# Second attention: x split into two fp16 halves before TensorE turns it, instead of after

## The chip, the cores and the metric

One core of one Trainium2 chip runs the whole kernel. Its engines are TensorE (PE, with PEld for its weight loads), VectorE (DVE), ScalarE (ACT), GpSimd (POOL) and SyncE (SP, which here only issues DMAs). The metric is device time of one execution in microseconds; the time of a version is the median of its runs.

## What is computed

A sequence `x` of 8 x 512 x 512 (fp32) goes through two layers, each a cross-attention and a feed-forward network, each on the layer-normalised x and added back:

```python
x = x + L0_xattn(layernorm(x), ctx, ...)   # 16 heads of 64
x = x + L0_ffn(layernorm(x), ...)
x = x + L1_xattn(layernorm(x), ctx, ...)   # 16 heads of 32: the "second attention"
x = x + L1_ffn(layernorm(x), ...)

def L1_xattn(x, context, mask, Wq, Wk, Wv, Wo):
    q, k, v = heads(x @ Wq), heads(context @ Wk), heads(context @ Wv)  # 77 keys
    scores = where(mask, q @ k.T * scale, -max)
    return merge(softmax(scores) @ v) @ Wo
```

## The kernel before

The kernel runs stage after stage (first attention, first FFN, second attention, second FFN) with a meeting of all engines and a preparation of weights between them. All of x stays in SBUF (`x_sb`, 32 tiles of 128 x 512). To get the precision of fp32 from fp16 matmuls, each operand is held as two fp16 halves, a high one and a low one (the rest), and a product is three matmul groups: `first3 = ((0, 0), (0, 1), (1, 0))`.

`attention(L, D, w, mask)` serves both attentions, L = 0 and L = 1. Its work runs in turns `it` = -1 to 8, one per sequence, each of 8 units `n`. A unit `u` is half of the heads for one tile `t` of 128 rows. `products(it, n)` gives the list of products of each unit, and every engine's program walks the same list, so the order within each engine is fixed by this list:

- `S` (scores, L590): TensorE multiplies, VectorE adds the mask (L731) and takes the maximum (L736), GpSimd subtracts it (L828), ScalarE takes the exponential (L694);
- `T` (L601): TensorE turns e, ScalarE copies the high half (L699), VectorE the low half (L741);
- `PV` (L616): TensorE multiplies with v, VectorE divides (L754, L760);
- `o` (L626): TensorE turns o, ScalarE copies the high half (L685), VectorE the low half (L786); `wo` (L635): the output projection, added to x by VectorE (L795);
- for the *next* sequence: `x0` to `x3` (L541) turn the four normalised tiles of x; ScalarE copies the high half out of PSUM (L669), VectorE takes the low half (L768); then `v` (L574), `q` (L551, L672, L771) and `k` (L562, L676, L776).

For L = 1 the order on TensorE is, with what each list adds around S, T and PV:

```python
before_t = {0: ["wo"], 1: ["x2"], 2: ["wo"], 3: ["q0"], 4: ["wo"], 5: ["q1"], 6: ["wo"], 7: ["q3"]}
after_t = {0: ["o", "x0"], 2: ["o"], 4: ["o"], 5: ["q2"], 6: ["o"]}
after_pv = {0: ["x1"], 1: ["x3"], 2: ["v0"], 3: ["k0"]}
```

In unit n, S is of unit n, T of the unit before and PV of the one before that. The items x, q, k, v, o and wo share a ring of three PSUM banks (`RING`, `room`): an item may start when the one three items earlier has been taken out (`f_free`).

The normalised x is made by ScalarE: `norm.normalise` (L420) writes x times rstd plus an offset in fp32 into one of two slots `norm.xn[t % 2]`. Tiles 0 and 1 of sequence it + 2 are made at the end of unit 7 of turn it; tile t + 2 follows right behind ScalarE's copy of turned tile t. The statistics come from VectorE (L370, L375) at unit 5, the rstd and offset from GpSimd (L390 to L414) behind them.

## Time and profile before

| | |
|---|---|
| median of 3 runs | 2439.48 us (2439.32 to 2441.8) |
| profiled execution: its time, its span | 2441.17 us, 2439.1 us |
| mean granted TensorE clock | 0.931 |
| busy over the span | PE 1979.0 us, DVE 1641.7, ACT 1051.5, POOL 588.3 |
| second attention with its preparation | from about 1385 to about 1835 us of the span |

The span is the time from the first to the last instruction of the profiled execution. A busy share over the whole span is a mean over four stages with different limits, so the rows below are of the second attention, by stretches and by single turns of its loop.

### The profile page before, as it was taken

To read this page: it belongs to the slowest core of one execution; us is meant where nothing else is said; L and a number is where in the kernel's file an instruction comes from. 1 tells how busy PE (TensorE), PEld (TensorE's weight loads), DVE (VectorE), ACT (ScalarE), POOL (GpSimd) and SP (SyncE) were. 2 spreads that over 40 slices of the span, in tenths; PEclk is the share of its full clock that TensorE was granted. 3 is DMA by queue.
4 is the path that set the end of the run, shared out by engine and by line. 5 is a ranking of instruction groups with operands and counts; after the bars stand their busy time and mean duration, and the time that the engine had idled before them with its cause. 6 is when DMAs were issued, how large, how long until landed. Compare 5 with 4: busy or idle time off the path is not lost. (4 is left out here: it accounts for less than half of the span.)

```text
span 2439.1 us, 35696 instructions
## 1 busy us (share of the span) xinstructions
PE 1979.0 (81%) x13832; PEld 1112.3 (46%) x13832; DVE 1641.7 (67%) x2560; ACT 1051.5 (43%) x1578; POOL 588.3 (24%) x553
## 2 busy tenths in 40 slices
PE   2689998989997499999999669999991777777776
PEld 2355565556564344444444246666660333333332
DVE  6456566656565645554443468888886699999997
ACT  2233333343333433333322244445545766666562
POOL 0122122212220010000110012222220366555662
PEclk9989999999997699999999879999996799999997
DMA  7000000000011100000000020000000000000000
GB/s 278 1 1 1 1 1 1 1 1 1 1 70 72 44 1 0 0 0 0 0 0 0 19 104 1 1 1 1 2 1 35 1 1 17 17 17 17 17 17 35
DMA packets 22261, 47.77 MB, mean 20 GB/s; under 512 B 4464, under 2 KB 4592, under 8 KB 20720
## 3 DMA queue, kind: packets, MB, share of 16 engines
q1 hardware_dynamic: 22144, 46.10, 5.2%
q8 instruction: 87, 1.43, 0.2%
q14 instruction: 30, 0.25, 0.0%
HBM read 37.71 MB, written 8.39 MB: 19 GB/s over the span
## 5 line engine op out<-in xcount | busy, mean ns | idle before, releaser
L828 POOL TENSOR_TENSOR work_mem<-work_mem 128x616 f32<-128x616 f32 x128 | 155.6, 1215 | 708.7 <-DVE work_mem L736 708.7
L551 PE MATMUL psum<-work_mem,w_mem 128*128 128x512 f16 x1152 | 283.2, 399 | 39.9 <-DVE work_mem L768 16.4
L635 PE MATMUL psum<-w_mem,work_mem 128*128 128x512 f16 x1152 | 267.6, 388 | 2.8 <-DVE work_mem L786 2.8
L1517 PE MATMUL psum<-work_mem,w_mem 128*128 128x512 f16 x1024 | 251.6, 397 | 6.8 <-DVE work_mem L1683 5.7
L699 ACT ACTIVATE work_mem<-psum 77x1024 f16<-77x1024 f32 x128 | 130.5, 1019 | 281.8 <-PE psum L601 281.7
L1162 PE MATMUL psum<-w_mem,work_mem 128*128 128x512 f16 x1024 | 232.0, 389 | 17.1 <-DVE work_mem L1223 17.1
L1148 PE MATMUL psum<-work_mem,w_mem 128*128 128x512 f16 x1024 | 241.9, 379 | 0.0
L1505 PE MATMUL psum<-w_mem 128*128 128x512 f16 x512 | 139.4, 398 | 111.8 <-DVE w_mem L1653 98.7
L741 DVE TENSOR_TENSOR work_mem<-psum,work_mem 77x1024 f16<-77x1024 f32 x128 | 155.7, 1216 | 63.1 <-ACT work_mem L699 63.1
L551 PEld LDWEIGHTS psum<-work_mem,w_mem 128*128 128x128 f16 x1152 | 113.9, 102 | 177.7 <-issue 24.1
L1747 POOL TENSOR_TENSOR work_mem<-work_mem 128x512 f32<-128x512 f32 x120 | 164.9, 1399 | 120.1 <-DVE work_mem L1646 120.1
L635 PEld LDWEIGHTS psum<-w_mem,work_mem 128*128 128x128 f16 x1152 | 114.0, 100 | 133.2 <-issue 11.3
L1517 PEld LDWEIGHTS psum<-work_mem,w_mem 128*128 128x128 f16 x1024 | 103.9, 102 | 138.7 <-issue 21.7
L1162 PEld LDWEIGHTS psum<-w_mem,work_mem 128*128 128x128 f16 x1024 | 101.7, 100 | 142.8 <-DVE work_mem L1223 15.8
L1231 DVE TENSOR_TENSOR work_mem<-psum,w_mem 128x512 f32<-128x512 f32 x32 | 22.1, 691 | 197.9 <-PE psum L1162 197.9
L1148 PEld LDWEIGHTS psum<-work_mem,w_mem 128*128 128x128 f16 x1024 | 100.2, 98 | 120.3
L694 ACT ACTIVATE work_mem<-work_mem,consts 128x616 f32<-128x616 f32 x128 | 102.7, 802 | 113.5 <-POOL work_mem L828 113.4
L771 DVE SCALAR_TENSOR_TENSOR work_mem<-psum,consts,work_mem 128x512 f16<-128x512 f32 x96 | 71.9, 749 | 114.6 <-ACT work_mem L672 114.5
L1248 POOL TENSOR_TENSOR x_sb<-x_sb,work_mem 128x512 f32 (+1 forms) x32 | 40.5, 1265 | 442.8 <-DVE work_mem L1231 442.8
L672 ACT ACTIVATE work_mem<-psum,consts 128x512 f16<-128x512 f32 x96 | 65.8, 686 | 185.5 <-PE psum L551 185.5
L590 PE MATMUL psum<-work_mem 128*128 128x154 f16 (+1 forms) x1152 | 128.4, 257 | 16.0 <-DVE work_mem L771 10.9
L601 PE MATMUL psum<-id,work_mem 128*77 128x128 f32 x1024 | 135.0, 275 | 4.8 <-DVE work_mem L741 4.4
(235 smaller groups left out, 3613.9 us busy)
## 6 DMA issues: line engine op xcount, KB each, us to landing
x_sb<-in_x SPq DMA_DIRECT2D x8, 1024.0 KB, 14.3
out_x<-x_sb SPq DMA_DIRECT2D x8, 1024.0 KB, 4.3
w_mem<-in_w_fc SPq DMA_DIRECT2D x1, 4096.0 KB, 14.7
work_mem<-in_w_proj SPq DMA_DIRECT2D x1, 4096.0 KB, 13.0
work_mem<-in_w2T SPq DMA_DIRECT2D x4, 1024.0 KB, 10.3
work_mem<-in_L_wkv SPq DMA_DIRECT2D x1, 3072.0 KB, 14.2
w_mem<-in_w1T SPq DMA_DIRECT2D x3, 1024.0 KB, 7.1
work_mem<-in_L_wq SPq DMA_DIRECT2D x1, 2048.0 KB, 7.7
```

The costliest lines, as they stand in the source:

```text
L551: last = pe.matmul(psum[:, bank(p), :], wq[:, wi, k, j * P:(j + 1) * P], xT[:, xi, k, :], start=(n == 0), stop=(n == 3 * KC - 1))
L590: last = pe.matmul(psum[:, bk, gi * HPG * NKEY:(gi + 1) * HPG * NKEY], q[:, b % 2, qi, g, t * P:(t + 1) * P], kbd[:, b % 2, ki, g, :, :].r ...
L601: last = pe.transpose(psum[0:NKEY, 2 + h // 4, (h % 4) * P:(h % 4 + 1) * P], e[:, g0 % 2, h, :], id32[:])
L635: last = pe.matmul(psum[:, bank(p), :], oT[:, t % 2, oi, c, :], wo[:, wi, c, :], start=(n == 0), stop=(n == 3 * OC - 1))
L699: act.activation(eT[0:NKEY, g0 % 2, 0].rearrange("p h n -> p (h n)"), psum[0:NKEY, 2:4, :].rearrange("p a n -> p (a n)"), ACT.Copy).then_i ...
L741: dve.tensor_tensor(eT[0:NKEY, g0 % 2, 1].rearrange("p h n -> p (h n)"), psum[0:NKEY, 2:4, :].rearrange("p a n -> p (a n)"), eT[0:NKEY, g0 ...
L828: pool.tensor_tensor(e[:, g0 % 2], e[:, g0 % 2], mx[:, g0 % 2].unsqueeze(2).to_broadcast([P, 8, NKEY]), ALU.subtract).then_inc(less, 1)
L1148: pe.matmul(bank, w["fcT"][:, n % KC, m * P:(m + 1) * P], xT[:, n // KC, n % KC, :], start=(n == 0), stop=False)
L1162: last = pe.matmul(psum[:, 6 + t % 2, :], h[:, i, m, t * P:(t + 1) * P], w["projT"][:, m, :], start=(m == 0 and i == 0), stop=(m == MH - 1 ...
L1505: ins = pe.matmul(psum[:, FB + t % 2, :], hq[:, m, t * P:(t + 1) * P], w["w2"][:, m, :], start=(m == 0), stop=(m == MH - 1))
L1517: last = pe.matmul(psum[:, m % FB, :], w["w1"][:, n % KC, m * P:(m + 1) * P], xT[:, n, :], start=(n == 0), stop=(n == 2 * KC - 1))
L1747: pool.tensor_tensor(y[:, m, :], y[:, m, :], s_b, ALU.mult).then_inc(scaled, 1)
```

## The change

For L = 1 alone, the split into two fp16 halves comes before the turning. ScalarE normalises a tile of x twice: to fp32 (`norm.xn`, as before) and, with the same bias and scale, to fp16 (`x16[:, t % 2, 0]`, semaphore `x_hi`). GpSimd subtracts the second from the first into `x16[:, t % 2, 1]` (`x_lo`). TensorE turns both halves with eight fp16 transposes into one PSUM bank, and ScalarE copies all 1024 columns to `xT` at once (`x_free`), where VectorE's low-half copy (L768) is left out. `x16` lies in a free part of `w_mem`. The bookkeeping of free banks is changed to count x apart. On GpSimd the new subtraction `x_less_hi` stands, for tiles 2 and 3, behind the maximum's subtraction (L828) of units 0 and 1, and for tiles 0 and 1 of sequence it + 2 behind that of unit 7.

```diff
--- before.py
+++ after.py
@@ -436,9 +436,9 @@
         offset_steps = sem("norm_offsets")
         zero4 = ctx.enter_context(nc.sbuf_tensor("zero4", [P, NT], F32))
         ATT = ("s_full", "s_free", "max", "less", "exp", "t_full", "t_hi", "t_free", "pv_full", "reciprocal", "pv_free",
-               "f_full", "f_hi", "f_free", "bo_added")
+               "f_full", "f_hi", "f_free", "bo_added", "x_hi", "x_lo", "x_free")
         att_sems = {n: sem(f"att_{n}") for n in ATT}
-        att_done = {"units": 0, "items": 0, "splits": 0, "bo": 0}
+        att_done = {"units": 0, "items": 0, "splits": 0, "bo": 0, "frees": 0}
         att_last = {}
 
         def at_least(eng, s, n):
@@ -463,10 +463,14 @@
             eT = s.cut([2, 2, 8, P], F16)
             mx, rinv = s.cut([2, 8], F32), s.cut([2, 8], F32)
             o = s.cut([2, 4, P], F32)
+            if L == 1:
+                spare = weights()
+                spare.at = 2 * (4 * KC * DM + 4 * CC * DM) + 3 * KC * HID
+                x16 = spare.cut([2, 2, DM], F16)
             oT = s.cut([2, 2, OC, P], F16)
             assert s.at <= (WORK_BYTES - TAIL0 if L == 0 else ATT1_END), s.at
             (s_full, s_free, smax, less, sexp, t_full, t_hi, t_free, pv_full, rec, pv_free, f_full, f_hi, f_free,
-             bo_added) = (att_sems[n] for n in ATT)
+             bo_added, x_hi, x_lo, x_free) = (att_sems[n] for n in ATT)
             cleared = sem(f"att{L}_cleared")
             wq, wkv, wo = w["wq"], w["wkv"], w["wo"]
             first3 = ((0, 0), (0, 1), (1, 0))
@@ -514,16 +518,20 @@
 
             turns = range(-1, NSEQ + 1)
             RING = 2 if L == 0 else 3
-            item, split = {}, {}
+            item, split, free, at_item = {}, {}, {}, {}
             for it in turns:
                 for n in range(NU):
                     for p in products(it, n):
                         if p[0] in "xqkvo" or p[0] == "wo":
                             item[p] = att_done["items"] + len(item)
-                        if p[0] in "xqkvo":
+                            at_item[item[p]] = p
+                            if L == 0 or p[0] != "x":
+                                free[p] = att_done["frees"] + len(free)
+                        if p[0] in "xqkvo" and p in free:
                             split[p] = att_done["splits"] + len(split)
             att_done["units"] += NSEQ * NU
             att_done["items"] += len(item)
+            att_done["frees"] += len(free)
             att_done["splits"] += len(split)
             att_last[L] = max(item[p] for p in item if p[0] in "qkv") + 1
 
@@ -531,11 +539,29 @@
                 return 8 - RING + item[p] % RING
 
             def tensor(pe):
+                def freed(p):
+
+                    if p in free:
+                        at_least(pe, f_free, free[p] + 1)
+                    else:
+                        at_least(pe, x_free, p[1] * NT + p[2] + 1)
+
                 def room(p):
-                    at_least(pe, f_free, item[p] - RING + 1)
+                    if item[p] - RING in at_item:
+                        freed(at_item[item[p] - RING])
+                    elif L == 1:
+                        at_least(pe, f_free, att_done["frees"] - len(free))
 
                 def turn_x(p, b, t):
                     room(p)
+                    if L == 1:
+                        pe.wait_ge(x_lo, b * NT + t + 1)
+                        for i in range(2):
+                            for k in range(KC):
+                                last = pe.transpose(bank16(bank(p))[:, i * KC + k, :],
+                                                    x16[:, t % 2, i, k * P:(k + 1) * P], id16[:])
+                        last.then_inc(f_full, 1)
+                        return
                     norm.wait_normalised(pe, b, t)
                     for k in range(KC):
                         last = pe.transpose(psum[:, bank(p), k * P:(k + 1) * P], norm.xn[:, t % 2, k * P:(k + 1) * P],
@@ -543,7 +569,7 @@
                     last.then_inc(f_full, 1)
 
                 def queries(p, b, j):
-                    at_least(pe, f_free, item["x", b, NT - 1] + 1)
+                    freed(("x", b, NT - 1))
                     room(p)
                     n = 0
                     for wi, xi in first3:
@@ -581,7 +607,7 @@
                     g0 = U0 + b * NU + u
                     t, hf = u // 2, u % 2
                     if u == 0:
-                        at_least(pe, f_free, max(item[p] for p in item if p[0] in "qk" and p[1] == b) + 1)
+                        at_least(pe, f_free, max(free[p] for p in free if p[0] in "qk" and p[1] == b) + 1)
                     at_least(pe, s_free, g0)
                     for bk in range(2):
                         for gi in range(GPB):
@@ -605,7 +631,7 @@
                 def values(b, u):
                     g0 = U0 + b * NU + u
                     if u == 0:
-                        at_least(pe, f_free, max(item[p] for p in item if p[0] == "v" and p[1] == b) + 1)
+                        at_least(pe, f_free, max(free[p] for p in free if p[0] == "v" and p[1] == b) + 1)
                     at_least(pe, pv_free, g0)
                     pe.wait_ge(t_free, g0 + 1)
                     for h in range(8):
@@ -627,7 +653,7 @@
                     last.then_inc(f_full, 1)
 
                 def project(p, b, t):
-                    at_least(pe, f_free, item["o", b, 2 * t + 1 if L == 0 else t] + 1)
+                    freed(("o", b, 2 * t + 1 if L == 0 else t))
                     room(p)
                     n = 0
                     for wi, oi in first3:
@@ -661,10 +687,22 @@
                                 project(p, b, i)
 
             def scalar(act):
+                def split_x(b, t):
+                    norm.normalise(act, b, t)
+                    if L == 1:
+                        act.activation(x16[:, t % 2, 0, :], x_sb[:, b * NT + t, :], ACT.Identity,
+                                       bias=norm.offset[:, t:t + 1], scale=norm.rstd[:, t:t + 1]).then_inc(x_hi, 1)
+
                 def item_hi(p):
                     kind, b, i = p
                     act.wait_ge(f_full, item[p] + 1)
                     got = psum[:, bank(p), :]
+                    if kind == "x" and L == 1:
+                        act.activation(xT[:, :, :, i * P:(i + 1) * P],
+                                       bank16(bank(p)).rearrange("p (i k) n -> p i k n", i=2), ACT.Copy).then_inc(x_free, 1)
+                        if i < NT - 2:
+                            split_x(b, i + 2)
+                        return
                     if kind == "x":
                         last = act.activation(xT[:, 0, :, i * P:(i + 1) * P], got.rearrange("p (k n) -> p k n", k=KC),
                                               ACT.Copy)
@@ -699,13 +737,13 @@
                     act.activation(eT[0:NKEY, g0 % 2, 0].rearrange("p h n -> p (h n)"),
                                    psum[0:NKEY, 2:4, :].rearrange("p a n -> p (a n)"), ACT.Copy).then_inc(t_hi, 1)
 
-                norm.normalise(act, 0, 0)
-                norm.normalise(act, 0, 1)
+                split_x(0, 0)
+                split_x(0, 1)
                 for it in turns:
                     for n in range(NU):
                         made = products(it, n)
                         for p in made:
-                            if p in split:
+                            if p in split or p[0] == "x":
                                 item_hi(p)
                             if p[0] == "T":
                                 turned_hi(p[1], p[2])
@@ -714,8 +752,8 @@
                                     if q_[0] == "S":
                                         exponentials(q_[1], q_[2])
                         if n == 7 and it + 2 < NSEQ:
-                            norm.normalise(act, it + 2, 0)
-                            norm.normalise(act, it + 2, 1)
+                            split_x(it + 2, 0)
+                            split_x(it + 2, 1)
 
             def vector(dve):
                 dve.memset(kbd.rearrange("p i a j h k -> p (i a j h k)"), 0.0)
@@ -810,7 +848,7 @@
                                 divide(p[1], p[2])
                             elif p[0] == "wo":
                                 add_to_x(p, p[1], p[2])
-                            else:
+                            elif p in split:
                                 item_lo(p)
                         if n == STATS and it + 2 < NSEQ:
                             if L == 0 and it == -1:
@@ -819,8 +857,20 @@
                             norm.statistics(dve, it + 2)
 
             def gpsimd(pool):
+                def x_less_hi(b, t):
+                    norm.wait_normalised(pool, b, t)
+                    pool.wait_ge(x_hi, b * NT + t + 1)
+                    pool.tensor_tensor(x16[:, t % 2, 1, :], norm.xn[:, t % 2, :], x16[:, t % 2, 0, :],
+                                       ALU.subtract).then_inc(x_lo, 1)
+
                 norm.rstds(pool, 0)
+                if L == 1:
+                    for t in range(NT):
+                        x_less_hi(0, t)
                 norm.rstds(pool, 1)
+                if L == 1:
+                    x_less_hi(1, 0)
+                    x_less_hi(1, 1)
                 for it in range(NSEQ):
                     for n in range(NU):
                         g0 = U0 + it * NU + n
@@ -831,8 +881,13 @@
                         if L == 0 and n < NT:
                             xt = x_sb[:, it * NT + n, :]
                             pool.tensor_tensor(xt, xt, bo_b, ALU.add).then_inc(bo_added, 1)
+                        if L == 1 and it + 1 < NSEQ and n < 2:
+                            x_less_hi(it + 1, n + 2)
                         if n == STATS and it + 2 < NSEQ:
                             norm.rstds(pool, it + 2)
+                        if L == 1 and n == NU - 1 and it + 2 < NSEQ:
+                            x_less_hi(it + 2, 0)
+                            x_less_hi(it + 2, 1)
 
             def nothing(sp):
                 pass
```

## Rows read from the trace of the kernel before

**Rows 1.** Windows, second attention: busy time (instructions) of each engine, granted clock
```profile
1600.00:1650.00 50.00, 46.72 (x469) 31.35 (x467) 40.49 (x69) 24.61 (x36) 11.28 (x12) 0.97 0.01 1
```

**Rows 2.** Waits, second attention: engine, line, releaser, total, times, longest
```profile
PE psum L590 <- DVE work_mem L771: 8.5, 6, 1.4
```

**Rows 3.** Timeline, steady turn: start, length, engine, line, operation, [idle before <- releaser]
```profile
1589.10 1.72 PE L590 MATMUL psum<-work_mem 128*128 128x308 f16 x6 [1.42 <-DVE work_mem L771]
...
1590.43 1.50 ACT L420 ACTIVATE work_mem<-x_sb,work_mem 128x512 f32<-128x512 f32 x2
...
1592.57 1.22 POOL L828 TENSOR_TENSOR work_mem<-work_mem 128x616 f32<-128x616 f32 x1 [2.89 <-DVE work_mem L736]
...
1595.12 1.02 ACT L699 ACTIVATE work_mem<-psum 77x1024 f16<-77x1024 f32 x1 [3.19 <-PE psum L601]
...
1595.36 0.60 PE L541 MATMUL psum<-id,work_mem 128*128 128x128 f32 x4
...
1596.04 0.80 ACT L694 ACTIVATE work_mem<-work_mem,consts 128x616 f32<-128x616 f32 x1
...
1596.88 0.95 PE L590 MATMUL psum<-work_mem 128*128 128x308 f16 x6
1597.22 0.58 ACT L669 ACTIVATE work_mem<-psum 128x512 f16<-128x512 f32 x1
...
1597.70 0.81 ACT L420 ACTIVATE work_mem<-x_sb,work_mem 128x512 f32<-128x512 f32 x1
...
1598.65 0.63 PE L541 MATMUL psum<-id,work_mem 128*128 128x128 f32 x4 [0.82 <-DVE work_mem L768]
...
1600.60 0.64 PE L541 MATMUL psum<-id,work_mem 128*128 128x128 f32 x4
...
1640.26 1.72 PE L590 MATMUL psum<-work_mem 128*128 128x308 f16 x6 [1.42 <-DVE work_mem L771]
```

**Rows 4.** Groups of instructions, second attention: count, busy us, mean ns
```profile
L768 DVE TENSOR_TENSOR work_mem<-psum,work_mem 128x512 f16<-128x512 f32 x28 | 19.1, 683 | 5.4 <-ACT work_mem L669 5.3
```

**Rows 5.** Timeline of the same turn, k copies
```profile
1614.63 1.72 ACT L676 ACTIVATE work_mem<-psum 32x308 f16<-32x308 f32 x4 [0.15 <-PE psum L562]
...
1616.39 1.95 DVE L776 TENSOR_TENSOR work_mem<-psum,work_mem 32x308 f16<-32x308 f32 x4 [0.78 <-ACT work_mem L676]
```

**Rows 6.** Last stage: timeline (L1483), groups (L1561), one line's ns min/median/max (L1739)
```profile
2003.66 0.39 PE L1483 MATMUL psum<-id,w_mem 128*128 128x128 f16 x4
...
2003.89 0.39 PE L1483 MATMUL psum<-id,work_mem 128*128 128x128 f16 x4
...
L1561 ACT ACTIVATE work_mem<-psum 128x1024 f16<-128x1024 f16 x32 | 31.0, 1012 | 1.2 <-PE psum L1483 1.1
...
L1739 POOL TENSOR_TENSOR work_mem<-work_mem,w_mem x32: 1149/1332/1616, 1889.3 to 2333.0; 128x512 f16<-128x512 f32 x32
```

**Rows 7.** One line's instructions, second attention: ns min/median/max
```profile
L828 POOL TENSOR_TENSOR work_mem<-work_mem x64: 1214/1215/1217, 1441.9 to 1826.9; 128x616 f32<-128x616 f32 x64
```

**Rows 8.** Timeline, turn -1 and turn 0
```profile
1415.56 1.52 ACT L420 ACTIVATE work_mem<-x_sb,work_mem 128x512 f32<-128x512 f32 x2 [14.23 <-POOL work_mem L414]
...
1421.15 4.04 PE L574 MATMUL psum<-w_mem,ctxT 128*77 128x512 f16 x9
...
1440.49 1.52 ACT L420 ACTIVATE work_mem<-x_sb,work_mem 128x512 f32<-128x512 f32 x2 [2.95 <-POOL work_mem L414]
...
1445.31 1.09 PE L541 MATMUL psum<-id,work_mem 128*128 128x128 f32 x4 [0.54 <-DVE work_mem L768]
...
1450.47 1.10 PE L601 MATMUL psum<-id,work_mem 128*77 128x128 f32 x8 [0.67 <-DVE work_mem L741]
```

**Rows 9.** Windows of 1 us: granted clock is the number behind POOL's
```profile
1442.00:1443.00 1.00, 0.92 (x5) 0.85 (x5) 0.00 (x0) 0.01 (x1) 1.00 (x1) 0.56 0.00 0
1448.00:1449.00 1.00, 1.00 (x7) 0.86 (x6) 0.51 (x1) 0.85 (x1) 1.00 (x1) 0.53 0.00 0
1592.00:1593.00 1.00, 1.00 (x6) 0.37 (x5) 0.49 (x1) 0.00 (x0) 0.43 (x1) 0.85 0.00 0
```

## The prediction

> **What bounds the kernel now.** I read the windows first: in the second attention TensorE is busy 46.72 of 50 us, VectorE 40.49, ScalarE 24.61, GpSimd 11.28 [rows 1]. ScalarE and GpSimd look free and VectorE near full, so the question is *when* in a turn each is free. Second, the waits of the stage: TensorE's are small, the largest 8.5 us for S (L590) behind the low half of q (L771) [rows 2]. Third, the timeline of one steady turn (S(0) starts at 1589.10 and again at 1640.26: 51.16 us) [rows 3]. TensorE runs in a fixed order around the x tiles: T(7), o, x0 (1595.36), PV, x1, S(1) (1596.88 to 1597.83), x2 (1598.65), T(0), PV, x3 (1600.60). In all of that it idles once, 0.82 us ahead of x2. The row names L768 as releaser, but x2's bank needs only o's release (three banks in the ring), while the normalisation of tile 2 (L420, 1597.70 plus 0.81) ends at 1598.51, 0.14 before x2. So **x2 already waits for the chain x0, ScalarE's copy, ScalarE's normalisation**: the one chain that the change lengthens has no slack.
>
> **Removed.** VectorE's x copy, 4 a sequence at 683 ns [rows 4], 2.7 us a turn. It is worth something only where TensorE waits for VectorE because of it. TensorE's other waits for VectorE come late in the turn, and the chain behind them starts at k0: ScalarE's k copies at 1614.63 wait for TensorE, VectorE then idles 0.78 us and takes them at 1616.39 [rows 5]. VectorE is caught up there, long after its last x copy. I take 0; the other bound is all of it.
>
> **TensorE.** Eight fp16 transposes replace four fp32 ones. Two groups of four fp16 ones start 0.23 us apart and last 0.39, so eight take 0.62 [rows 6]; four fp32 take 0.60 [rows 3]. Cost 0.
>
> **New prices on the chain x0 to x2.**
> - ScalarE's copy, 1024 wide, fp16 from PSUM: 1.01 us [rows 6]; the next instruction starts 0.92 after a 1024-wide one (1595.12 to 1596.04), 0.48 after a 512-wide one (1597.22 to 1597.70) [rows 3].
> - The second activation, to fp16, isn't in the trace. Upper bound: the same operands with an fp32 result, 0.81; lower: a plain fp16 copy, 0.58 [rows 3]. I take 0.81, as function, bias and scale are the same. The next starts after 0.70 (two take 1.50).
> - GpSimd's subtraction, fp16 from fp32: its like in the last stage takes 1.15 to 1.62 us, median 1.33 [rows 6]. L828, GpSimd's work in this stage, takes 1214 to 1217 ns in all its 64 calls [rows 7], so nothing disturbs GpSimd here; I take the undisturbed 1.15.
> - 0.15 us for each hand-over (the 0.14 above).
>
> **Start of the turn.** ScalarE's splits at the end of n = 7 begin at 1590.43 [rows 3]. hi(0) ends 1591.95, hi(1) 1593.3; GpSimd's lo(0) runs 1592.1 to 1593.25 and lo(1) 1593.45 to 1594.6. **L828 of unit 0 is queued behind both**: it starts at 1594.6, not 1592.57, and ends at 1595.8. That just fits: exp(0) started at 1596.04, behind T(7)'s copy, and can still. x0 was taken at 1595.36 and x1 after it, both behind lo(1): not late. What hides this step is ScalarE's wait for T(7); without that cover exp(0) would be 2 us late.
>
> **x2 and x3.** x0's copy starts at 1597.22 as before, the normalisation of tile 2 at 1598.14, hi(2) runs 1598.84 to 1599.65, lo(2) 1599.8 to 1600.95; x2 at 1601.1 against 1598.65: **2.45 late**, TensorE idle from 1597.83, 3.3 us in place of 0.82. Everything behind x2 on TensorE waits with it. GpSimd then has L828 of unit 1 (1.22) ahead of lo(3), which ends at 1603.3; hi(3), behind x1's copy, ends at 1602.0 and isn't last. x3 at 1603.45 against 1600.60. I take **2.8 a turn** (2.5 to 3.2 with the bounds above). T(1) then finds its inputs ready: its exp(1) and T(0)'s copies end about 2 us ahead of it. Nothing later gives this back: up to k0 TensorE had no waits, and those after it are tied to k0.
>
> **First turns.** Turn -1 has nothing beside it. Splits from 1415.56 [rows 8]: hi(0) 1417.1, lo(0) 1418.4, x0 to 1419.6 (0.62 at full clock; six matmuls of S take 1.72 at the low one against 0.95 [rows 3], so 1.1), copy, normalisation and hi(2) to 1422.2, lo(2) 1423.5, x2 1423.6; x1's copy and hi(3) to 1424.5, lo(3) 1425.8, x3 1425.9 to 1427.0. The v0 matmuls started at 1421.15: **5.8 late**. Turn 0 starts its splits at 1440.49 [rows 8] and x0 waits at once: lo(0) 1443.3, lo(1) 1444.7, L828 1445.9, x0's copy 1446.75, hi(2) 1449.2, lo(2) 1450.5, x2 1450.6 against 1445.31, 5.3; T(1) waited 0.67 of its own at 1450.47, which takes part: **4.6**. Turns 1 to 6 are steady, **6 x 2.8 = 16.8**; turn 7 has no x. Without the clock: 5.8 + 4.6 + 16.8 = 27.2 us.
>
> **Clock.** Once a turn TensorE idles, 1.42 us being the longest gap [rows 3], and S(0) at 1589.10 runs slow (1.72 us, against 0.95 for S(1)); the granted clock is between its levels of 1.2 and 2.4 GHz in the stretch from 1592, 0.85 [rows 9], so it was low for some 3.3 us. Such a stretch does 1.65 us less work. The new gap, 3.3 us, is longer than that one, so I expect a second stretch a turn; x3's own wait (0.4) hides part: **1.2 x 6 = 7.2 us**, between 0 and 2.8 a turn. The first two turns stand low already.
>
> The Trainium skill (TensorE: Matmul & The Clock Gate, Part 1) says that the throttled state is the default and only activity lifts it. By it a fall after the new gap is to be expected, and the rows agree in so far as a shorter gap was followed by one. The same page (Part 4: PE-mode transpose) says that transposes don't count as busy in the same way; x2 and T(0), which follow the gap, are transposes, and by it the low stretch would be the longer one of the rival below.
>
> **Sum.** 27.2 + 7.2 = 34.4 us. The profiled execution has a span of 2439.1 and a time of 2441.17, 1.7 above the median of the runs, 2439.48. 2439.5 + 34.4 = 2473.9, I say **2474** (span 2473.5).
>
> **Rivals.**
> - *The clock holds.* Only the waits are added: 2439.5 + 27.2 = 2467. For it: the 0.82 gap before x2 drew no fall, so where a gap lies may count.
> - *The clock stays low longer.* In turn 0, among x and T transposes, it is low from 1442 to 1448, 6.5 us [rows 9]. Then 3.25 less 0.4 is 2.8 a turn: 27.2 + 16.8 = 44.0, 2483.
> - *Half as late.* ScalarE and GpSimd take their lower bounds, and VectorE, relieved, shortens the waits at the turn's end (L590's 8.5 us in the stage, 1.2 a turn): a steady turn loses 1.3 and the first two 9: 7.8 + 9, 2456.
> - *Hidden.* The chain fits behind TensorE's PV, x1 and S(1): 2439.5. Against it: that work is over at 1597.83, and x2 waits already.
> - *Faster.* VectorE's work is the bound of the turn: then each of the 8 sequences gains its 2.7, 21.9 in all, 2418. It decides only if TensorE's waits behind VectorE begin with the x copies and lo(2) is done by 1598.5. For it: VectorE's 81% and L768 in the waits. Against: VectorE's idle gap at k0, and x2's true releaser.
>
> **How the numbers follow.** Forecast 0.55 (2464 to 2481 alone), clock holds 0.15, long clock 0.14, half as late 0.07, hidden 0.04, faster 0.05. The first three hold 0.84; with the bounds of 2.5 and 3.2 a turn they lie between 2458 and 2488, which is the range. The runs shown spread 0.1%, so 0.2% (4.9 us) is about what can be told from no change. Slower 0.91, same 0.04, faster 0.05.
>
> **What the profile after would show.** TensorE idle about 3.3 us ahead of x2 in each turn, released by GpSimd's new subtraction; that subtraction at 1.15 us, ScalarE's second activation near 0.8, its copy 1.0; steady turns of 55 us in place of 51.16; two low-clock stretches a turn; VectorE 22 us less busy; the other stages unchanged. The forecast is wrong if x2 starts within 1 us of S(1)'s end, if GpSimd's subtraction is far from 1.2 us, or if TensorE's waits at the turn's end disappear.

## The result, and the profile after

The changed kernel takes 2471.39 us (2469.69 to 2472.23, 4 runs), the kernel before beside it 2439.96 us: ratio 1.0128, 95% interval 1.0112 to 1.0144, 31.4 us slower. The profiled execution has a span of 2469.4 us, 30.3 above that of before.

From the page of the changed kernel, the span and the busy time of each engine:

```profile
span 2469.4 us, 36016 instructions
...
PE 1975.3 (80%) x13960; PEld 1116.6 (45%) x13960; DVE 1623.3 (66%) x2528; ACT 1088.1 (44%) x1610; POOL 624.7 (25%) x585
```

VectorE has 18.4 us less to do, ScalarE 36.6 and GpSimd 36.4 more; TensorE's busy time is about the same. Fifty microseconds of a steady turn, from the windows view (columns as in [rows 1]):

```profile
1612.00:1662.00 50.00, 43.02 (x466) 30.22 (x464) 35.48 (x61) 26.66 (x36) 13.72 (x15) 0.97 0.01 1
```

TensorE is busy 43.02 of 50 us, where it was 46.72 [rows 1]. VectorE fell by 5 us in the same stretch, more than its 2.7 us of x copies: it waits more, too. What TensorE waits for, from the waits of the second attention (1430 to 1890); L561 is the transpose of x, L863 GpSimd's new subtraction:

```profile
PE psum L561 <- POOL w_mem L863: 34.7, 9, 4.7
...
PE psum L616 <- DVE work_mem L809: 10.9, 7, 2.4
...
PE psum L616 <- DVE work_mem L769: 5.0, 7, 1.9
```

The waits of S for VectorE (L616, which was L590) are 10.9 and 5.0 us, the first 10.9 in before too over this stretch, so nothing was won there. The new line is the first: 34.7 us behind GpSimd's subtraction. The timeline of a steady turn shows it (columns as in [rows 3]; L420 and L693 are ScalarE's two activations, L701 its 1024-wide copy, L732 the exponential, L878 GpSimd's subtraction of the maximum, which was L828):

```profile
1607.39 0.96 PE L616 MATMUL psum<-work_mem 128*128 128x308 f16 x6 [1.42 <-DVE work_mem L809]
...
1610.37 1.16 POOL L863 TENSOR_TENSOR w_mem<-work_mem,w_mem 128x512 f16<-128x512 f32 x1 [2.39 <-ACT w_mem L693]
...
1611.78 1.16 POOL L863 TENSOR_TENSOR w_mem<-work_mem,w_mem 128x512 f16<-128x512 f32 x1 [0.26 <-ACT w_mem L693]
...
1612.09 0.61 PE L561 MATMUL psum<-id,w_mem 128*128 128x128 f16 x8
...
1612.89 1.22 POOL L878 TENSOR_TENSOR work_mem<-work_mem 128x616 f32<-128x616 f32 x1
...
1614.14 0.81 ACT L732 ACTIVATE work_mem<-work_mem,consts 128x616 f32<-128x616 f32 x1 [1.27 <-POOL work_mem L878]
...
1615.33 1.01 ACT L701 ACTIVATE work_mem<-psum 128x1024 f16<-128x1024 f16 x1
...
1616.24 0.81 ACT L420 ACTIVATE work_mem<-x_sb,work_mem 128x512 f32<-128x512 f32 x1
...
1616.94 0.81 ACT L693 ACTIVATE w_mem<-x_sb,work_mem 128x512 f16<-128x512 f32 x1
...
1617.89 1.15 POOL L863 TENSOR_TENSOR w_mem<-work_mem,w_mem 128x512 f16<-128x512 f32 x1 [3.78 <-ACT w_mem L693]
...
1619.19 1.01 PE L561 MATMUL psum<-id,w_mem 128*128 128x128 f16 x8 [4.65 <-POOL w_mem L863]
...
1619.99 1.93 PE L627 MATMUL psum<-id,work_mem 128*77 128x128 f32 x8
...
1622.45 0.65 PE L561 MATMUL psum<-id,w_mem 128*128 128x128 f16 x8
```

The reader follows it from the top. S(0) starts at 1607.39, and x0 at 1612.09. On GpSimd, L878 of unit 0 (1612.89) stands behind the two subtractions of 1610.37 and 1611.78, and the exponential (1614.14) waits for it. Behind the exponential come x0's copy (1615.33), the normalisation of tile 2 (1616.24), its fp16 activation (1616.94) and GpSimd's subtraction (1617.89 to 1619.04); x2 starts 0.15 later, at 1619.19, and TensorE had been idle for 4.65 us. Then T(0) takes 1.93 us for eight transposes that took 1.10 at full clock [rows 8], as the clock is low. The windows of 1 us around it (the granted clock stands behind GpSimd's busy time):

```profile
1608.00:1609.00 1.00, 1.00 (x7) 0.52 (x6) 0.97 (x4) 0.99 (x2) 0.00 (x0) 1.00 0.00 0
1619.00:1620.00 1.00, 0.81 (x9) 0.84 (x9) 0.00 (x0) 1.00 (x2) 1.00 (x2) 0.58 0.00 0
1622.00:1623.00 1.00, 1.00 (x31) 1.00 (x28) 0.00 (x0) 1.00 (x2) 0.00 (x0) 0.72 0.00 0
```

At S(0) (1608) the clock is at its upper level, where before it was low [rows 3, 9]; at x2 (1619, 0.58) it has fallen, and it comes back within 1622. So **there is still one low stretch a turn, and it has moved** from S(0) to x2. In turns 2 to 6 it is about as long as before. In turn 1 and in turn 0 it is longer:

```profile
1506.00:1507.00 1.00, 0.00 (x0) 0.00 (x0) 0.97 (x4) 1.00 (x2) 0.00 (x0) 0.76 0.00 0
1513.00:1514.00 1.00, 1.00 (x11) 0.87 (x10) 0.84 (x1) 1.00 (x3) 0.00 (x0) 0.83 0.00 0
```

```profile
1448.00:1449.00 1.00, 0.00 (x0) 0.00 (x0) 0.31 (x1) 1.00 (x2) 0.39 (x1) 0.74 0.00 0
1462.00:1463.00 1.00, 1.00 (x9) 0.95 (x9) 0.85 (x2) 0.35 (x1) 0.00 (x0) 0.93 0.00 0
```

Between the two windows of each pair the granted clock is 0.50 throughout. In turn 1 the clock falls in 1506, while TensorE idles ahead of x2 (1509.33), and is back in 1513, 6.8 us later; in turn 0 it is low from 1448 to 1462, where before it was low from 1442 to 1448 [rows 9].

The k copies, which answer to [rows 5], stand as before: in the turn shown ScalarE's idles 0.15 us behind TensorE, and VectorE's 0.78 us behind ScalarE's.

The first turns, answering to [rows 8]:

```profile
1416.71 0.81 ACT L420 ACTIVATE work_mem<-x_sb,work_mem 128x512 f32<-128x512 f32 x1 [14.23 <-POOL work_mem L414]
...
1427.71 3.94 PE L600 MATMUL psum<-w_mem,ctxT 128*77 128x512 f16 x9
...
1456.95 1.01 PE L561 MATMUL psum<-id,w_mem 128*128 128x128 f16 x8 [3.08 <-POOL w_mem L863]
...
1462.05 1.13 PE L627 MATMUL psum<-id,work_mem 128*77 128x128 f32 x8
```

The splits start at 1416.71, 1.15 us later than before: that much had come from the stages ahead of this one, which aren't changed. The prices of the new instructions, by line (ns min/median/max):

```profile
L863 POOL TENSOR_TENSOR w_mem<-work_mem,w_mem x32: 1151/1154/1162, 1418.4 to 1784.4; 128x512 f16<-128x512 f32 x32
```

```profile
L693 ACT ACTIVATE w_mem<-x_sb,work_mem x32: 797/801/810, 1417.4 to 1783.4; 128x512 f16<-128x512 f32 x32
```

```profile
L701 ACT ACTIVATE work_mem<-psum x32: 1003/1013/1024, 1420.7 to 1787.7; 128x1024 f16<-128x1024 f16 x32
```

Steady turns, from one x0 to the next, last 54.7 us (1612.09 to 1666.83) against 51.2. The difference of 3.56 us splits, to within 0.02, by the starts of both timelines:

| piece | before [rows 3] | after | difference |
|---|---|---|---|
| S(0) to x0 | 6.26 | 4.70 | -1.56 |
| x0 to x2 | 3.29 | 7.10 | +3.81 |
| x2 to x3 | 1.95 | 3.26 | +1.31 |
| x3 to the next S(0) | 39.66 | 39.68 | +0.02 |

### The profile page after: what moved, and what is told of

It reads as the page before. It is cut to its first block and busy times, and to the rows that moved or that the text cites. A ratio compares the mean times of both kernels' runs of the same rounds, so it can differ in the third digit from the quotient of the medians.

```text
span 2469.4 us, 36016 instructions
## 1 busy us (share of the span) xinstructions
PE 1975.3 (80%) x13960; PEld 1116.6 (45%) x13960; DVE 1623.3 (66%) x2528; ACT 1088.1 (44%) x1610; POOL 624.7 (25%) x585
## 5 line engine op out<-in xcount | busy, mean ns | idle before, releaser
L878 POOL TENSOR_TENSOR work_mem<-work_mem 128x616 f32<-128x616 f32 x128 | 155.6, 1216 | 659.2 <-DVE work_mem L774 659.2
L661 PE MATMUL psum<-w_mem,work_mem 128*128 128x512 f16 x1152 | 260.6, 381 | 2.8 <-DVE work_mem L824 2.8
L1217 PE MATMUL psum<-w_mem,work_mem 128*128 128x512 f16 x1024 | 233.6, 391 | 17.1 <-DVE work_mem L1278 17.1
L779 DVE TENSOR_TENSOR work_mem<-psum,work_mem 77x1024 f16<-77x1024 f32 x128 | 155.8, 1217 | 103.2 <-ACT work_mem L737 103.2
L732 ACT ACTIVATE work_mem<-work_mem,consts 128x616 f32<-128x616 f32 x128 | 102.6, 802 | 109.6 <-POOL work_mem L878 109.6
L627 PE MATMUL psum<-id,work_mem 128*77 128x128 f32 x1024 | 140.5, 282 | 4.1 <-DVE work_mem L779 3.8
L616 PE MATMUL psum<-work_mem 128*128 128x154 f16 (+1 forms) x1152 | 124.5, 253 | 16.8 <-DVE work_mem L809 10.9
```

Source lines behind the costliest of these rows:

```text
L616: last = pe.matmul(psum[:, bk, gi * HPG * NKEY:(gi + 1) * HPG * NKEY], q[:, b % 2, qi, g, t * P:(t + 1) * P], kbd[:, b % 2, ki, g, :, :].r ...
L627: last = pe.transpose(psum[0:NKEY, 2 + h // 4, (h % 4) * P:(h % 4 + 1) * P], e[:, g0 % 2, h, :], id32[:])
L661: last = pe.matmul(psum[:, bank(p), :], oT[:, t % 2, oi, c, :], wo[:, wi, c, :], start=(n == 0), stop=(n == 3 * OC - 1))
L779: dve.tensor_tensor(eT[0:NKEY, g0 % 2, 1].rearrange("p h n -> p (h n)"), psum[0:NKEY, 2:4, :].rearrange("p a n -> p (a n)"), eT[0:NKEY, g0 ...
L878: pool.tensor_tensor(e[:, g0 % 2], e[:, g0 % 2], mx[:, g0 % 2].unsqueeze(2).to_broadcast([P, 8, NKEY]), ALU.subtract).then_inc(less, 1)
L1217: last = pe.matmul(psum[:, 6 + t % 2, :], h[:, i, m, t * P:(t + 1) * P], w["projT"][:, m, :], start=(m == 0 and i == 0), stop=(m == MH - 1 ...
```

## The experiments

All are timed against runs of the kernel before on the same chip. "Turn" is the distance of two x0 starts in the trace, as the mean of the five distances from turn 1 to turn 6. By this measure the kernel before has 51.2 and the changed one 54.8 (55.0 for the first distance).

| run | time us | before beside it | ratio, 95% interval | turn us | x0 to x2 |
|---|---|---|---|---|---|
| split_first | 2465.39 | 2440.27 | 1.0100, 1.0083 to 1.0117 | 53.3 | 4.81 or 6.19 |
| before_norm_first | 2440.76 | 2440.27 | 0.9998, 0.9988 to 1.0008 | 51.2 | 2.81 |
| no_low_half | 2454.05 | 2440.27 | 1.0057, 1.0037 to 1.0077 | 51.3 (52.1, then 51.1) | 4.42 |
| before_no_copy | 2440.84 | 2440.27 | 1.0000, 0.9990 to 1.0009 | 51.3 | 3.29 |
| x_later | 2460.31 | 2439.85 | 1.0080, 1.0064 to 1.0097 | 51.3 and 54.3 in turn | 7.4 or 8.8 |
| before_x_later | 2440.32 | 2439.85 | 1.0000, 0.9991 to 1.0010 | 51.3 | 8.60 |
| x_later_split_first | 2461.01 | 2439.85 | 1.0087, 1.0070 to 1.0104 | 51.3 and 54.3 in turn | 7.4 or 8.8 |
| fill_gap | 2467.83 | 2439.85 | 1.0112, 1.0095 to 1.0129 | 54.0 | 5.77 or 7.16 |
| second_activation_twice | 2479.76 | 2440.00 | 1.0169, 1.0152 to 1.0186 | 56.1 | 6.42 or 7.80 |
| before_stats_early | 2434.39 | 2440.00 | 0.9973, 0.9964 to 0.9983 | 50.5 | 3.29 |
| after_stats_early | 2465.35 | 2440.00 | 1.0107, 1.0090 to 1.0124 | 54.2 | 7.10 |
| before_stats_4 | 2430.33 | 2440.99 | 0.9951, 0.9937 to 0.9964 | 49.64 | 3.29 |

**split_first**: the copy out of the chain.

```diff
 if kind == "x" and L == 1:
+    if i < NT - 2:
+        split_x(b, i + 2)
     act.activation(xT[:, :, :, i * P:(i + 1) * P], ..., ACT.Copy).then_inc(x_free, 1)
-    if i < NT - 2:
-        split_x(b, i + 2)
```

> The changed kernel with one swap on ScalarE: behind turned tile 0 or 1 it first makes the two activations of tile 2 or 3 and only then copies the turned tile out. Theory (the chain from x0 over ScalarE and GpSimd to x2 holds TensorE up): the copy's 0.92 us leave the chain, x2 starts about 0.9 us earlier in the turn, the steady turn falls from 54.7 to between 53.2 and 53.8, and with turns -1 and 0 the time falls by 8 to 12 us, to about 2461. Rival (the time goes to ScalarE's added work as such, wherever it stands): no change from 2471, as ScalarE does the same work, or slower by some us, as the copies and their banks come 1.5 us later.

It is 6.0 us faster than the changed kernel, below the 8 to 12 expected, but the chain answers as the theory has it and the rival doesn't: x2 comes 6.19 us behind x0 in place of 7.10, so 0.91 less, in turns of one sort. In the others it comes after 4.81: there the clock is low at S(0), T(7) is later, and GpSimd's queue is hidden again. The turn of 53.3 is within the expected 53.2 to 53.8.

**before_norm_first**: the same swap in the kernel before, to find x2's true releaser.

```diff
-if kind == "x" and i < NT - 2: norm.normalise(act, b, i + 2)   # behind the copy
+if kind == "x" and L == 1 and i < NT - 2: norm.normalise(act, b, i + 2)   # ahead of it
```

> The kernel before with the same swap in the second attention: ScalarE normalises tile 2 or 3 first and then copies the high half of the turned tile 0 or 1. Theory (x2 waits for the normalisation, though the trace names VectorE's copy L768): x2 starts 0.4 to 0.5 us earlier in each turn, the time falls by 3 to 4 us, to about 2436. Rival (L768 is the true releaser): L768 comes 0.7 us later and so does x2, slower by 4 to 6 us, about 2445.

The timeline of one turn (L420 normalises, L671 copies the high half of x, L770 is VectorE's low half, which was L768; x0 at 1594.06, x2 at 1596.87):

```profile
1594.06 0.60 PE L541 MATMUL psum<-id,work_mem 128*128 128x128 f32 x4
...
1595.92 0.80 ACT L420 ACTIVATE work_mem<-x_sb,work_mem 128x512 f32<-128x512 f32 x1
...
1596.63 0.58 ACT L671 ACTIVATE work_mem<-psum 128x512 f16<-128x512 f32 x1
...
1596.87 0.63 PE L541 MATMUL psum<-id,work_mem 128*128 128x128 f32 x4 [0.34 <-DVE work_mem L788]
...
1597.24 0.69 DVE L770 TENSOR_TENSOR work_mem<-psum,work_mem 128x512 f16<-128x512 f32 x1 [0.49 <-ACT work_mem L671]
```

x2 starts 0.15 us behind the end of the normalisation and 0.37 us *before* L770 starts. So L768 cannot have been its releaser, and x2 comes 2.81 us behind x0 in place of 3.29, as the theory said. This run alone doesn't show that the normalisation is the releaser: VectorE's low half of o (L788, the row's name), which frees x2's bank, ends 0.12 us before x2 here. The run before_no_copy, below, separates the two. The time didn't fall by the 3 to 4 us: x3 follows 5.12 behind x0 in place of 5.24, so only 0.12 of the 0.48 is left there, and the turn is no shorter. Four of its five distances are 51.4 to 51.6; the fifth, 50.0, has no low stretch.

**no_low_half**: GpSimd out of the chain.

```diff
-pool.tensor_tensor(x16[:, t % 2, 1, :], norm.xn[:, t % 2, :], x16[:, t % 2, 0, :],
-                   ALU.subtract).then_inc(x_lo, 1)
-pe.wait_ge(x_lo, b * NT + t + 1)
+pe.wait_ge(x_hi, b * NT + t + 1)
```

> The changed kernel without GpSimd's subtraction in the second attention: the low half of x is left out (zeros in its place, turned as before), and TensorE waits for ScalarE's second activation. Theory: 1.15 us and a hand-over leave the chain, and L828's counterpart is no longer queued behind two subtractions, so that x2 starts about 2.7 us earlier; with the gap down to 2 us the low-clock stretch costs less; steady turn 50.8 to 51.8 in place of 54.7, time 2442 to 2450. Rival (ScalarE's longer work is the cause, GpSimd lies beside it): 2461 to 2471.

```profile
1606.31 0.61 PE L562 MATMUL psum<-id,w_mem 128*128 128x128 f16 x8
...
1609.78 0.81 ACT L694 ACTIVATE w_mem<-x_sb,work_mem 128x512 f16<-128x512 f32 x1
...
1610.73 0.61 PE L562 MATMUL psum<-id,w_mem 128*128 128x128 f16 x8 [1.98 <-ACT w_mem L694]
```

(x0, the fp16 activation of tile 2, x2.) x2 comes 4.42 us behind x0, 2.68 earlier than in the changed kernel, against an expected 2.7; the turn is 51.1 from turn 2 on, within the expected 50.8 to 51.8, and there is no low stretch in it (turn 1, of 52.1, has one). The time of 2454 lies above the expected range by 4; the splits of turn -1 start at 1423.99 here, 7.3 us later than in the changed kernel, as GpSimd's steps for the rstd, which stand behind the writing of the zeros, begin at 1422.00 in place of 1414.72. Without that it would be about 2447, an estimate. ScalarE's longer work, which this kernel keeps, has a price all the same: x2 comes 4.42 us behind x0 where before it came after 3.29, and x3 follows it after 2.32 in place of 1.95, 1.5 us together. The turn is as long as before only because the low stretch at S(0), worth 1.56 us, isn't there.

**before_no_copy**: what VectorE's copies were worth.

```diff
-last = dve.tensor_tensor(xT[:, 1, :, i * P:(i + 1) * P], got[all 128 columns], ...)
+last = dve.tensor_tensor(xT[:, 1, :, i * P:i * P + 4], got[4 columns of each block], ...)
```

> The kernel before with VectorE's low-half copy of x in the second attention cut to 4 of 128 columns of each block (the rest of the low half is left out, zeros). It measures what the VectorE work removed by the change is worth by itself. Theory: nothing, 2438 to 2442, the steady turn stays at 51.16. Rival (VectorE's work bounds the turn): 8 x 2 to 2.7 us less, about 2420.

```profile
1596.63 0.63 PE L542 MATMUL psum<-id,work_mem 128*128 128x128 f32 x4 [0.83 <-ACT work_mem L420]
```

Nothing, to 0.1%. This takes VectorE's copy from 0.68 us to 0.17, three quarters of what the change takes off it, and that had no price. The row is x2: with VectorE's copy over long before, it comes 3.29 us behind x0 and 0.83 us idle as in the kernel before, now named for ScalarE's normalisation (L420), whose end is 0.15 us ahead of it. So the normalisation was the releaser of x2.

**x_later** and its control **before_x_later**: another place for x2 and x3.

```diff
-before_t = {0: ["wo"], 1: ["x2"], 2: ["wo"], ...}
-after_t = {0: ["o", "x0"], 2: ["o"], ...}
-after_pv = {0: ["x1"], 1: ["x3"], 2: ["v0"], 3: ["k0"]}
+before_t = {0: ["wo"], 1: [], 2: ["wo", "x2"], ...}
+after_t = {0: ["o", "x0"], 2: ["o", "x3"], ...}
+after_pv = {0: ["x1"], 2: ["v0"], 3: ["k0"]}
```

> The changed kernel with x2 and x3 later in the second attention's order on all engines: x2 behind wo of unit 2 and x3 behind o of unit 2, ahead of v0, in place of two places in unit 1. No engine's work changes. Theory (the loss of a steady turn is the wait for a chain that is too long for its place): T(0), PV, S(2) and wo, some 4.8 us, now lie in the gap, x2 and x3 find their halves ready, the steady turn falls from 54.7 to between 50.5 and 51.5, the time to between 2443 and 2451. Rival (ScalarE and GpSimd are short of time as a whole in the first units): the wait moves along to x2's new place or to T(1), turn above 53, time above 2460.

> The kernel before with the same later places of x2 and x3, as the control of the run above. Theory: it has 0.82 us of wait ahead of x2 to win in a turn, so 0 to 0.8 us a turn: 2434 to 2441. If it won several us a turn, the gain of the run above would be that of the order and not of the hidden chain.

The changed kernel gains 11.1 us by it and the kernel before nothing, so the gain is that of the hidden chain. It is half of what was expected: the time lies above the theory's 2443 to 2451 and just in the rival's range (above 2460). The waits say where the rest is (same columns as above; L627 is T, L779 the low half of T, L833 the addition that frees wo's bank):

```profile
PE psum L627 <- DVE work_mem L779: 9.4, 11, 2.5
...
PE psum L561 <- DVE x_sb L833: 7.4, 6, 1.2
...
PE psum L561 <- POOL w_mem L863: 4.3, 3, 3.3
```

The wait for GpSimd fell from 34.7 to 4.3 us, in three places of turn 0. In its place T waits 9.4 us for VectorE's low half of the T before, which had 2.2 in the changed kernel (ScalarE copies T(0) only behind the split of tile 3), and x3 waits 7.4 us for wo's bank. The rival had the first of these; the second is this order's own fault. Of the distances, 51.3 and 54.3 in turn, the longer ones have a low stretch at S(0) and the shorter ones have none.

**x_later_split_first**: both at once.

> Both at once on the changed kernel: later places of x2 and x3, and ScalarE's split of the next tile ahead of the copy of the turned one. Theory: in the steady turns the chain is hidden already, so nothing more there; in turns -1 and 0, which have little to hide it, 0.9 us each: 2 us below the run with the later places alone. Rival (the two gains add up in every turn): 8 us or more below it.

No gain over x_later at all, where 2 us were expected: 0.7 us the other way, within the spread. x2 came 0.9 us earlier in turn -1 (4.01 behind x0 in place of 4.92), without effect on the time. The two gains don't add, which is what gains on one chain would do.

**fill_gap**: TensorE kept busy in its gap.

```diff
+if b > 0 and t == 2:
+    for _ in range(14):
+        pe.matmul(psum[:, bank(p), :], wq[:, 0, 0, 0:P], wkv[:, 0, 0, 0:512], start=True, stop=True)
 pe.wait_ge(x_lo, b * NT + t + 1)
```

> The changed kernel with 14 extra matmuls of 512 columns (about 3.0 us at full clock, their result is overwritten) on TensorE in its gap of 4.6 us ahead of x2, in every turn but turn -1. Nothing waits less or more; only the engine isn't idle. Theory (the low-clock stretch behind the gap costs 1.3 us between x2 and x3): x2 stays 7.1 us behind x0, x3 follows it after 2 us in place of 3.2, the steady turn falls to between 53.2 and 53.8, also if the low stretch goes back to the turn's end, where it hides part of GpSimd's queue; time 2462 to 2467. Rival (the clock costs nothing, as the engine would wait anyway): 54.7 and 2471, or more by the extra matmuls.

TensorE in one turn (L560 the extra matmuls, L565 x0, x2 and x3, L631 T):

```profile
1719.14 0.61 PE L565 MATMUL psum<-id,w_mem 128*128 128x128 f16 x8
...
1723.27 3.19 PE L560 MATMUL psum<-w_mem 128*128 128x512 f16 x14 [1.68 <-DVE work_mem L828]
1726.30 0.61 PE L565 MATMUL psum<-id,w_mem 128*128 128x128 f16 x8
1726.75 1.05 PE L631 MATMUL psum<-id,work_mem 128*77 128x128 f32 x8
...
1728.57 0.61 PE L565 MATMUL psum<-id,w_mem 128*128 128x128 f16 x8 [0.17 <-POOL w_mem L867]
```

With 3.19 us of matmuls that serve nothing, x2 comes 7.16 us behind x0 as before and T(0) takes 1.05 us in place of 1.93; x3 follows x2 after 2.27 in place of 3.26. The kernel is 3.6 us *faster* than the changed one, in which TensorE rests; by the ratios to before it is 3.4 us, and the two intervals just overlap, so the trace is the better evidence. Between the two x0 of turns 5 and 6, where no low stretch falls, the turn lasts 53.8 us in place of 54.7. So the low clock behind the gap costs about 1 us a turn. In three of the six turns the low stretch is back at S(0), with x2 5.77 behind x0; with them the mean turn is 54.0 and the time 2467.83, both a little above the expected 53.2 to 53.8 and 2462 to 2467.

**second_activation_twice**: a dose on the chain.

```diff
 if L == 1:
+    if t >= 2: act.activation(junk16, x_sb[:, b * NT + t, :], ACT.Identity, ...)
     act.activation(x16[:, t % 2, 0, :], x_sb[:, b * NT + t, :], ACT.Identity, ...)
```

> The changed kernel with one more activation of the same size and operands on ScalarE (into a scratch tile) between the two of tiles 2 and 3, in each of the 8 sequences: the suspected chain longer by 0.70 us, nothing removed. Theory: x2 starts 0.7 us later behind x0 (7.8 in place of 7.1), the steady turn is 0.7 to 1.4 us longer, the time 6 to 11 us longer: 2477 to 2482. Rival (ScalarE has slack there): 2471.

```profile
1617.20 0.61 PE L563 MATMUL psum<-id,w_mem 128*128 128x128 f16 x8
...
1622.05 0.81 ACT L698 ACTIVATE work_mem<-x_sb,work_mem 128x512 f16<-128x512 f32 x1
...
1622.75 0.81 ACT L700 ACTIVATE w_mem<-x_sb,work_mem 128x512 f16<-128x512 f32 x1
...
1623.70 1.15 POOL L870 TENSOR_TENSOR w_mem<-work_mem,w_mem 128x512 f16<-128x512 f32 x1 [4.49 <-ACT w_mem L700]
...
1625.00 1.01 PE L563 MATMUL psum<-id,w_mem 128*128 128x128 f16 x8 [5.36 <-POOL w_mem L870]
```

(x0; the extra activation, L698; the fp16 one; GpSimd's subtraction; x2.) 0.70 us more on ScalarE is 0.70 us more from x0 to x2, and 8.4 us on the time, in the expected range: 1.05 us a sequence. The chain has no slack between x0 and x2. The part above 0.70 goes with the clock: in four of the six steady turns the low stretch at x2 lasts 6 to 7 us (1512 to 1518, 1566 to 1573, 1679 to 1686, 1734 to 1740), and in turns 1 and 2, where x2 comes 6.42 behind x0, there is one at S(0) as well.

**before_stats_early**, **after_stats_early** and **before_stats_4**: what the waits late in the turn hang on.

```diff
-STATS = 3 if L == 0 else 5
+STATS = 3 if L == 0 else 2    # 4 in before_stats_4
```

> The kernel before with the statistics of x for the sequence after the next (VectorE's 2.7 us block and GpSimd's rstd behind it) at unit 2 of the second attention's turn in place of unit 5. It tests what the waits late in the turn hang on, of which the prediction said that they are tied to k0 and give nothing. Theory now (they hang on VectorE's block at unit 5): waits of 0.43, 0.60 and 1.42 us and the low-clock stretch behind them go in part, 1 to 4 us a turn, time 2412 to 2433. Rival (tied to k0's chain whatever stands behind it): 2438 to 2441, or slower if the block holds S(4) up.

> The changed kernel with the same move of the statistics. If the waits late in the turn and the wait for x2 are two separate costs, the difference between this and the run before it stays near that of the two kernels, 31 us, or 28 to 40 as the low-clock stretch is paid in one and not in the other. If the changed kernel could now use VectorE's relief, the difference would shrink below 20 us.

> The kernel before with the statistics at unit 4 in place of 5 (the run at unit 2 left one wait of 2.06 us ahead of S(5) in place of three that sum to 2.45). Theory (the waits late in the turn are VectorE's total work between k0 and q3, with the block among it or ahead of it): the wait moves to S(6) or S(7) and stays near 2 us, turn 50.8 to 51.3, time 2432 to 2439. Rival (a place exists where the block costs nothing): turn below 50, time below 2429.

At unit 2 the block gives 5.6 us to the kernel before, a turn of 50.5: less than the theory's 1 to 4 us a turn, and the time of 2434.39 lies 1.4 above its range and below the rival's. It gives 6.0 to the changed kernel; the difference of the two is 31.0 us, in the expected 28 to 40, so the two costs are separate. At unit 4 it gives 10.7 us: **2430.33 us, the fastest of all**, ratio 0.9951. The turn of 49.64 is what the rival had (below 50), not the theory (50.8 to 51.3); the time is below the theory's 2432 and 1.3 above the rival's 2429. But the cause is not the rival's either. Its timeline (VectorE's statistics L370, TensorE's two long waits of the turn behind VectorE, and wo, L635):

```profile
1618.11 2.46 DVE L370 BATCH_NORM_STATS2 work_mem<-x_sb 128x6 f32<-128x512 f32 x4
...
1627.02 0.63 PE L626 MATMUL psum<-id,work_mem 128*128 128x128 f32 x4 [0.86 <-DVE work_mem L760]
...
1634.57 0.96 PE L590 MATMUL psum<-work_mem 128*128 128x308 f16 x6 [1.43 <-DVE work_mem L771]
...
1635.37 2.75 PE L635 MATMUL psum<-w_mem,work_mem 128*128 128x512 f16 x12
```

TensorE's waits sum to 0.86 + 1.43 = 2.29 us, hardly less than the 0.43 + 0.60 + 1.42 of before. But wo behind S(0) takes 2.75 us here, S(0) 0.96 in place of 1.72: no low stretch follows, in any of the steady turns. Of the gain of 1.54 us a turn 0.16 is that of the waits; the rest is the clock's.

## Why the prediction was right, and where it was not

The time lay in the range and 2.6 us below the forecast. Point by point:

- **x2 waits for ScalarE's chain already**: right; before_norm_first shows that L768 is not the releaser, before_no_copy that the normalisation is, and second_activation_twice that the longer chain has no slack.
- **VectorE's relief is worth nothing**: right (before_no_copy, 0.0%). Of the waits late in the turn the prediction said that nothing later gives time back since they are tied to k0. For this change that held, as x3 to the next S(0) takes 39.66 and 39.68 us; but tied to k0 alone they are not, as the place of VectorE's statistics moves them (before_stats_4).
- **The prices**: GpSimd's subtraction 1.15 us predicted, 1.154 measured, undisturbed in all 32 calls; the second activation 0.81, 0.801; the copy 1.01, 1.013; eight transposes 0.62, 0.61. VectorE is 18.4 us less busy; 22 were predicted.
- **The queue on GpSimd ahead of L828**: the prediction costed it at nothing because ScalarE's wait for T(7) hides it, and named 2 us as the price if that cover went. The cover went: S(0) and wo run at full clock now, T(7) is 1.56 us earlier, and the exponential waits 1.27 us for GpSimd. Little of the time changes by it, as the same 1.56 us were won ahead.
- **x2 late**: 2.45 predicted, 2.25 measured from S(0) on (11.80 in place of 9.55). TensorE's gap ahead of it is 4.65 us where 3.3 were predicted, since TensorE gets there sooner at full clock and the chain doesn't.
- **A second low-clock stretch a turn**: wrong. This is the step that failed. There is one stretch, as before, and it moved to x2. The prediction added 1.2 us a turn for the new one and left the old one in place. Measured are +1.31 between x2 and x3 and -1.56 ahead of x0, of which most is given back as the lost cover. The sum of a steady turn came out at 3.56, against 2.8 + 1.2 = 4.0; six turns, with the end of the stage, 21.2 us against 24. That the total came out so near is in part luck: the 1.56 us won at S(0) were lost again but for 0.2, so leaving the old stretch in place did little harm to the sum. The rest was sized well: without a low stretch (fill_gap) x3 follows x2 0.32 us later than before, which with the 2.25 makes 2.6, against 2.8; and the stretch at x2 costs 1.0, against 1.2.
- **Turn -1**: 5.8 predicted; v0 comes at 1427.71 in place of 1421.15, less the 1.15 of the earlier stages 5.4. By S(0) of turn 0 (1439.22 before, 1445.68 after) 5.3 are left. **Turn 0**: 4.6 predicted; T(1) is 5.1 us further behind, but by the x0 of turn 1 only 3.0 are left. Two low stretches that before had, at 1466 and at S(0) of turn 1 (1486), aren't there after, and each is worth 1.7 us; of that 1.2 is lost again in between, most of it to a wait for VectorE (0.92 us at 1490.32). A term mis-sized by 1.6, by the clock again.
- Together: 5.3 + 3.0 + 21.2 = 29.5 us in the stage, and 1.15 in the stages ahead, make the 30.7 between the ends of the stage; the spans differ by 30.3. The forecast was 34.4. The bounds that the prediction gives (2.5 and 3.2 a turn, the clock from nothing to 2.8) add up to 2465 to 2486; its stated range is wider than they are, by 7 us below, and the result lies within either.
- **The rivals**: "the clock holds" forecast 2467 and is wrong in its cause, as the low stretch at x2 is there and costs 1 us a turn (fill_gap). The Trainium skill (TensorE: Matmul & The Clock Gate, Part 1) has only activity lift the throttled state; the gap of 4.65 us was followed by the fall (0.58 at 1619), which agrees, and with the gap filled it wasn't. The longer stretch, which the prediction worked out beside the same page's Part 4, came in one steady turn of six (turn 1, 6.8 us); in the other five the clock was back as soon as before (within 1622 in the turn shown), so its 2483 was too high. "Half as late", "hidden" and "faster" fall with x2's wait of 4.65 us, GpSimd's full 1.154 us and before_no_copy.

What stays open: why one low stretch follows gaps that sum to about 2.4 us at one place and none follows gaps that sum to 2.3 at another (before_stats_4), and in which turns it falls in split_first and fill_gap, and why it is longer in turn 1 and in some turns of second_activation_twice. In one turn of before_norm_first none follows the very gaps (0.60 and 1.42 us) that one follows in the others. The runs show where it fell, not why there. An order in which all four x tiles are split a turn ahead wasn't tried.

## What to carry to other kernels

An engine that is nearly full by its busy share isn't therefore the one to relieve: look where its idle gaps lie, and whether the engine that sets the time waits for it *because of* the work taken off it. Ahead of moving work to engines that look free, follow the chain that the work stands in: here 3.8 us were added between two transposes that had no slack, and 0.0 us were removed. The releaser that a view names is the last semaphore event near by; a wait that ends 0.14 us behind one instruction's end and is named for another deserves a test.

## What the runs showed of the hardware

- A kernel with 14 useless matmuls in TensorE's gap takes 2467.8 us, the one in which it rests 2471.4.
- Moving 2.7 us of VectorE's work by one unit of the loop, with the sum of TensorE's waits almost the same (2.45 and 2.29 us a turn), took the low-clock stretch out of every steady turn and 10.7 us off the time.
- ScalarE's 1024-wide copy out of PSUM takes 1.013 us with fp16 in PSUM, and 1.019 with fp32 in it (77 partitions there, 128 here): the narrower type saves next to nothing.
